# One transposed tile for memory probabilities and the small x and y columns

## The edit

The memory probabilities go to columns 0 to 31 of one tile xyp, x columns to 32 and up, y columns to 64 and up. It is transposed once per iteration, so it holds the small columns of sequence t-1 beside the memory probabilities of t-3. ScalarE copies the transposed tile to xyT[:, 1], and 32 partitions of it, shifted, to xyT[:, 0]. The attended product takes its memory part from xyT[:, 1], last instead of first. ps_m goes, and ps_o takes two banks.

```diff
-    xy = sb("xy", [128, 2, 2, 128], F32R)
+    xyp = sb("xyp", [128, 2, 128], F32R)
-    pm = sb("pm", [128, 2, 128], F32R)
-    pmT = sb("pmT", [128, 256], F32R)
-    ps_m = psum("ps_m", [128, 2, 256])
-    ps_o = psum("ps_o", [128, 2, 256])
+    ps_o = psum("ps_o", [128, 2, 512])
...
@ ScalarE, iteration t
-                wait(act, pm_tr, n)
-                high = pm[:, :, 0:2 * MEM].rearrange("p k (i m) -> p k i m", i=2)
+                act.wait_ge(xy_tr, t)
+                high = xyp[:, :, 0:2 * MEM].rearrange("p k (i m) -> p k i m", i=2)
...
+            if 1 <= t <= B + 2:
+                act.wait_ge(xy_tr, t)
+                wait(act, s_mm, min(t - 1, B))
+                wait(act, pv_mm, t - 3)
+                act.activation(xyT[:, 1, :], ps_t[:, 0, :], ACT.Copy).then_inc(xyT_cp, 1)
             if 0 <= t - 1 < B:
-                n = t - 1
-                act.wait_ge(pt_tr, n + 1)
-                wait(act, s_mm, n)
-                act.activation(ptT[:], ps_m[:, 1, :], ACT.Copy).then_inc(ptT_cp, 1)
-                act.wait_ge(xy_tr, n + 1)
-                act.activation(xyT[:], ps_t[:], ACT.Copy).then_inc(xyT_cp, 1)
+                act.activation(ptT[:], ps_t[:, 1, :], ACT.Copy).then_inc(ptT_cp, 1)
+                act.activation(xyT[Y_AT:Y_AT + 32, 0, :], ps_t[X_AT:X_AT + 32, 0, :], ACT.Copy).then_inc(xT_cp, 1)
...
@ VectorE
-            if 0 <= t - 2 < B:
-                n = t - 2
-                dve.wait_ge(pm_tr, n + 1)
-                wait(dve, pv_mm, n)
-                dve.tensor_copy(pmT[:], ps_m[:, 0, :]).then_inc(pmT_cp, 1)
...
@ TensorE
                 pe.wait_ge(pt_ready, n + 1)
+                wait(pe, xyT_cp, n)
                 wait(pe, ptT_cp, n)
-                wait(pe, pmT_cp, n - 1)
+                wait(pe, xT_cp, n)
...
-                pe.wait_ge(xy_ready, n + 1)
-                wait(pe, xyT_cp, n)
-                for i in range(2):
-                    for k in range(2):
-                        ins = pe.transpose(ps_t[:, i, k * 128:(k + 1) * 128], xy[:, k, i, :].bitcast(F32), ident[:])
+            if 1 <= t <= B + 2:
+                pe.wait_ge(xy_ready, min(t, B))
+                wait(pe, pm_ready, t - 2)
...
+                for k in range(2):
+                    ins = pe.transpose(ps_t[:, 0, k * 128:(k + 1) * 128], xyp[:, k, :].bitcast(F32), ident[:])
                 ins.then_inc(xy_tr, 1)
...
-                pe.wait_ge(pmT_cp, n + 1)
                 pe.wait_ge(probsT_cp, n + 1)
                 wait(pe, h2_ready, n)
                 for k in range(2):
                     q = slice(k * 128, (k + 1) * 128)
-                    pe.matmul(ps_o[:, k, 0:DZ], pmT[:, q], vmem[:], start=True, stop=False)
                     for i in range(2):
-                        ins = pe.matmul(ps_o[:, k, 0:DZ], probsT[:, i, q], v[:, n % 2, i, :], start=False, stop=(i == 1))
+                        pe.matmul(ps_o[:, k, 0:DZ], probsT[:, i, q], v[:, n % 2, i, :], start=(i == 0), stop=False)
+                pe.wait_ge(xyT_cp, t)
+                for k in range(2):
+                    q = slice(k * 128, (k + 1) * 128)
+                    ins = pe.matmul(ps_o[:, k, 0:DZ], xyT[:, 1, q], vmem[:], start=False, stop=True)
                 ins.then_inc(pv_mm, 1)
...
-                pe.wait_ge(pm_ready, n + 1)
+                pe.wait_ge(exp_done, n + 1)
...
-                wait(pe, pmT_cp, n)
-                for k in range(2):
-                    ins = pe.transpose(ps_m[:, 0, k * 128:(k + 1) * 128], pm[:, k, :].bitcast(F32), ident[:])
-                ins.then_inc(pm_tr, 1)
...
+                pe.wait_ge(xT_cp, n + 1)
                 pe.wait_ge(qT_cp, n + 1)
                 pe.wait_ge(v_cp, n + 1)
```

More of the change, by code:

```diff
@@ L53 @@
 TABLE_AT = 2 * DZ
+X_AT, Y_AT = 32, 64
 SPARE = 2 * TB
@@ L205, in attention @@
     xyT_cp = sem("xyT_ready")
+    xT_cp = sem("xT_ready")
     q_mm = sem("q_made")
@@ L216, in attention @@
     probs_tr = sem("probs_transposed")
-    pm_tr = sem("memory_probs_transposed")
     probsT_cp = sem("probsT_ready")
-    pmT_cp = sem("pmT_ready")
     pv_mm = sem("attended_made")
@@ L339, in _ @@
         pool.memset(probs[:], 0.0).then_inc(pool_set, 1)
-        pool.memset(pm[:].bitcast(F32), 0.0).then_inc(pool_set, 1)
-        pool.memset(xy[:].bitcast(F32), 0.0).then_inc(pool_set, 1)
+        pool.memset(xyT[:].bitcast(F32), 0.0).then_inc(pool_set, 1)
+        pool.memset(xyp[:].bitcast(F32), 0.0).then_inc(pool_set, 1)
         pool.wait_ge(pool_set, 7)
         for col in (1, 5, 9, 13):
-            ins = pool.memset(xy[:, :, 1, col:col + 1].bitcast(F32), 1.0)
+            ins = pool.memset(xyp[:, :, Y_AT + col:Y_AT + col + 1].bitcast(F32), 1.0)
         ins.then_inc(pool_set, 1)
@@ L530, in _ @@
         done(dve.tensor_tensor(row_c[:, 130:330], ps_s[:, 1, 138:338], bo_x[:], ALU.add))
-        dve.tensor_tensor(masks[:, 0:1], ident[:, 0:1], ident[:, 2:3], ALU.add)
-        dve.tensor_tensor(masks[:, 1:2], ident[:, 4:5], ident[:, 6:7], ALU.add)
+        dve.tensor_tensor(masks[:, 0:1], ident[:, Y_AT:Y_AT + 1], ident[:, Y_AT + 2:Y_AT + 3], ALU.add)
+        dve.tensor_tensor(masks[:, 1:2], ident[:, Y_AT + 4:Y_AT + 5], ident[:, Y_AT + 6:Y_AT + 7], ALU.add)
         blocks = ident[:, 0:32].rearrange("p (a b m) -> p b a m", b=2, m=MEM)
@@ L546, in _ @@
             for k in range(2):
-                dve.tensor_copy(xy[:, k, 0, 4 * i:4 * i + 4].rearrange("p (i c) -> p i c", i=2),
+                dve.tensor_copy(xyp[:, k, X_AT + 4 * i:X_AT + 4 * i + 4].rearrange("p (i c) -> p i c", i=2),
                                 part[:, 128:130].unsqueeze(1).to_broadcast([128, 2, 2]))
         done(dve.tensor_scalar(small_w[:], row_hi[0][:].bitcast(F32), masks[:, 0:1], None, ALU.mult))
-        for part, mask in ((row_lo[0][:], masks[:, 1:2]), (row_hi[1][:].bitcast(F32), ident[:, 1:2]),
-                           (row_lo[1][:], ident[:, 5:6])):
+        for part, mask in ((row_lo[0][:], masks[:, 1:2]), (row_hi[1][:].bitcast(F32), ident[:, Y_AT + 1:Y_AT + 2]),
+                           (row_lo[1][:], ident[:, Y_AT + 5:Y_AT + 6])):
             dve.wait_ge(set_dve, n_set[0])
@@ L577, in _ @@
                 src = probs[:, :, 0:MEM].unsqueeze(2).to_broadcast([128, 2, 2, MEM])
-                high = pm[:, :, 0:2 * MEM].rearrange("p k (i m) -> p k i m", i=2)
-                low = pm[:, :, 2 * MEM:4 * MEM].rearrange("p k (i m) -> p k i m", i=2)
+                high = xyp[:, :, 0:2 * MEM].rearrange("p k (i m) -> p k i m", i=2)
+                low = xyp[:, :, 2 * MEM:4 * MEM].rearrange("p k (i m) -> p k i m", i=2)
                 dve.tensor_tensor(low, src, high.bitcast(F32), ALU.subtract).then_inc(pm_ready, 1)
@@ L637, in _ @@
                 wait(dve, xy_tr, n)
-                y = xy[:, :, 1, 0:16].rearrange("p k (s i c) -> p k s i c", s=4, i=2)
+                y = xyp[:, :, Y_AT:Y_AT + 16].rearrange("p k (s i c) -> p k s i c", s=4, i=2)
                 dve.tensor_copy(y[:, :, :, 0, 0], r1[:].unsqueeze(2).to_broadcast([128, 2, 4])).then_inc(rhi_ready, 1)
@@ L653, in _ @@
                 dve.wait_ge(uk_ready, n + 1)
-                xs = xy[:, :, 0, 0:8].rearrange("p k (s i c) -> p k s i c", s=2, i=2)
+                xs = xyp[:, :, X_AT:X_AT + 8].rearrange("p k (s i c) -> p k s i c", s=2, i=2)
                 dve.tensor_copy(xs[:, :, 0], uk[:].unsqueeze(2).to_broadcast([128, 2, 2, 2])).then_inc(ukhi_ready, 1)
@@ L750, in _ @@
                 pe.wait_ge(pt_ready, n + 1)
+                wait(pe, xyT_cp, n)
                 wait(pe, ptT_cp, n)
-                wait(pe, pmT_cp, n - 1)
+                wait(pe, xT_cp, n)
                 for k in range(2):
-                    ins = pe.transpose(ps_m[:, 1, k * 128:(k + 1) * 128], pt[:, k, :], ident[:])
+                    ins = pe.transpose(ps_t[:, 1, k * 128:(k + 1) * 128], pt[:, k, :], ident[:])
                 ins.then_inc(pt_tr, 1)
-                pe.wait_ge(xy_ready, n + 1)
-                wait(pe, xyT_cp, n)
-                for i in range(2):
-                    for k in range(2):
-                        ins = pe.transpose(ps_t[:, i, k * 128:(k + 1) * 128], xy[:, k, i, :].bitcast(F32), ident[:])
+            if 1 <= t <= B + 2:
+                pe.wait_ge(xy_ready, min(t, B))
+                wait(pe, pm_ready, t - 2)
+                if t > B:
+                    pe.wait_ge(xyT_cp, t - 1)
+                    pe.wait_ge(ptT_cp, B)
+                    pe.wait_ge(xT_cp, B)
+                for k in range(2):
+                    ins = pe.transpose(ps_t[:, 0, k * 128:(k + 1) * 128], xyp[:, k, :].bitcast(F32), ident[:])
                 ins.then_inc(xy_tr, 1)
```

## What the kernel has to compute

```python
h = patches @ W1.T @ W2.T + b2                       # 255 tokens x 192 per sequence
xn = layernorm(h)
cat = concat([xn, memory])                           # 8 memory rows
q, k, v = cat @ Wq + bq, cat @ Wk + bk, cat @ Wv + bv
att = softmax(q @ k.T * D**-0.5)
att = att * (row < 255)                              # memory rows give no output
h = h + ((att @ v) @ Wo + bo)[:255]
h = h + experts(layernorm(h))                        # top 2 of 8, with a capacity
```

## The kernel as it stood

| what | value |
|---|---|
| time, median of 3 | 1578.31 us (1576.81 to 1578.98) |
| profiled execution | 1579.05 us, span 1577.3 us |
| TensorE matmul busy | 1474.0 us, 93% |
| VectorE busy | 1124.6 us, 71% |
| ScalarE busy | 953.6 us, 60% |
| GpSimd busy | 1149.6 us, 73% |
| TensorE busy, 130 to 490 us | 115.06 + 113.46 + 115.91 of 360 us |
| VectorE busy, 130 to 490 us | 109.08 + 103.26 + 103.34 us |
| first matmul of the experts' hidden layer | after 547 us |

### Profiler output for the unedited kernel

How to read it: one execution, slowest core, us unless ns; L and a number is a source line. 1 busy time by engine, 2 the same in 40 slices (tenths; PEclk the granted TensorE clock), 3 DMA queues, 4 the chain that set the end, 5 groups by cost and what they waited for, 6 DMA issues and landing times.

```text
span 1577.3 us, 31419 instructions
## 1 busy us (share of the span) xinstructions
PE 1474.0 (93%) x9530; PEld 1432.0 (91%) x9530; DVE 1124.6 (71%) x3171; ACT 953.6 (60%) x2067; POOL 1149.6 (73%) x935
## 2 busy tenths in 40 slices
PE   5999999989994199999999999999999999999996
PEld 4899888889894099999999999999999999999996
DVE  3589989878887466666676666766676676666764
ACT  1577777667774056666566665656666566666653
POOL 2027777777777358878888888888888887888885
PEclk8899999999997599999999999999999999999998
DMA  1345776435443234545445445444545444444443
GB/s 41 115 140 116 129 152 128 82 74 94 88 79 75 65 75 92 106 95 103 104 94 104 98 98 107 93 103 94 105 99 99 104 94 103 98 99 106 92 105 48
DMA packets 171977, 153.67 MB, mean 97 GB/s; under 512 B 56498, under 2 KB 148529, under 8 KB 171810
## 3 DMA queue, kind: packets, MB, share of 16 engines
q0 software_dynamic: 60160, 63.58, 25.3%
q1 hardware_dynamic: 111650, 88.08, 21.2%
HBM read 56.90 MB, written 58.49 MB: 73 GB/s over the span
## 4 chain that ended last, share of the span: by engine, by line
PE 64%; issue 0%; DMA 0%; POOL 0%; DVE 0%; ACT 0%; SPq 0%; POOLq 0%
PE ps_hid L1434 31%; PE ps_y L1445 20%; PE ps_y L1447 9%; PE ps_xT L1419 4%; POOL out L1333 0%; DMA xrow<-normalized_tokens,tab 0%; DMA tab<-slot_table 0%; POOL xrow L1321 0%; DVE xmain_lo L1377 0%; ACT xmain_hi L1342 0%; DVE xrest_lo L1378 0%; SPq L1302 0%; DVE yrow L1406 0%; ACT yrow L1371 0%; ACT xrest_hi L1343 0%
## 5 line engine op out<-in xcount | busy, mean ns | idle before, releaser
L1333 POOL DMA_INDIRECT out<-yrow,tab x276 | 438.2, 1588 | 124.7 <-issue 102.0
L1445 PE MATMUL ps_y<-wout,hid_hi 128*128 128x384 f32 x1656 | 483.5, 362 | 0.0
L1321 POOL DMA_INDIRECT xrow<-normalized_tokens,tab x276 | 384.6, 1393 | 101.8 <-issue 72.9
L1398 DVE SCALAR_TENSOR_TENSOR hid_lo<-ps_hid,hid_hi 128x384 fp32r<-128x384 f32 x552 | 307.7, 558 | 198.0 <-ACT hid_hi L1363 198.0
L1447 PE MATMUL ps_y<-wout,hid_lo 128*128 128x192 f32 x1656 | 414.6, 250 | 0.0
L1363 ACT ACTIVATE hid_hi<-ps_hid 128x384 fp32r<-128x384 f32 x552 | 271.7, 492 | 221.9 <-PE ps_hid L1434 221.9
L1447 PEld LDWEIGHTS ps_y<-wout,hid_lo 128*128 128x128 f32 x1656 | 316.4, 191 | 0.0
L1445 PEld LDWEIGHTS ps_y<-wout,hid_hi 128*128 128x128 f32 x1656 | 311.0, 188 | 0.0
L1046 POOL DMA_INDIRECT slot_table<-entry,idx x224 | 226.4, 1011 | 67.5 <-issue 67.3
L1371 ACT ACTIVATE yrow<-ps_y,tab 128x192 f32<-128x192 f32 x276 | 116.5, 422 | 160.1 <-PE ps_y L1447 159.9
L1434 PE MATMUL ps_hid<-xmain_hi,wmain_hi 128*128 128x384 f32 x552 | 187.7, 340 | 2.1 <-DVE xrest_lo L1378 2.1
(11 more groups left out here) (288 smaller groups left out, 2813.8 us busy)
## 6 DMA issues: line engine op xcount, KB each, us to landing
wrest<-wi_rest_all SPq DMA_DIRECT2D x92, 384.0 KB, 3.0
out<-h SPq DMA_DIRECT2D x64, 192.0 KB
normalized_tokens<-xn SPq DMA_DIRECT2D x64, 192.0 KB
p<-in_x SPq DMA_DIRECT2D x127, 64.0 KB
wo_all<-in_L_ffn_wo SPq DMA_DIRECT2D x8, 576.0 KB
xrow<-normalized_tokens,tab POOLq DMA_INDIRECT x276, 3.3
out<-yrow,tab POOLq DMA_INDIRECT x276, 3.6
normalized_tokens<-xn SPq DMA_DIRECT2D x64, 64.0 KB
```

The lines of the kernel that those rows point to most:

```text
L1321: pool.indirect_dma_start(xrow[:, b % 3, j, :], None, xs_dram, bass.IndirectOffsetOnAxis(ap=tab[:, b % 4, j, 0:1].bitcast(I32), axis=0), b ...
L1333: pool.indirect_dma_start(out, bass.IndirectOffsetOnAxis(ap=tab[:, b % 4, j, 0:1].bitcast(I32), axis=0), yrow[:, b % 2, j, :], None, bound ...
L1398: dve.scalar_tensor_tensor(hid[1][:, f, :], ps_h[:, f % 3, 0:TB], 0.0, hid[0][:, f, :].bitcast(F32), ALU.max, ALU.subtract).then_inc(h_lo, 1)
L1445: pe.matmul(ps_y[:, j, 0:2 * D], slots_f[0], wout[:, b % 2, f, :, :].rearrange("p h d -> p (h d)"), start=(f == 0), stop=False)
```

## Forecast, written ahead of the run

Attention loop bound by TensorE in step with a VectorE-ScalarE chain, GpSimd limiting one iteration in four; 12 us plus 3 to 4, less end losses, sum 13 us: 1565 us, 8 times in 10 between 1555 and 1575.

## On the chip

The edit saved 0.88% of the run time.

The kernel after takes 1564.38 us (1563.81 to 1565.41, four runs), the kernel before 1578.64 us (1576.81 to 1579.64) beside it: a ratio of 0.9912, 95% interval 0.9895 to 0.9929, or 14.3 us less. The forecast was 1565 us.

A forecast was written before the change was run, and what follows sets the result against it.

The forecast's parts named there:

- 13 us of gain: Whole kernel: 12 us from 13 groups with table DMAs plus 3 to 4 from 12 earlier iterations, less some loss.
- 0.3 us per iteration in three of four: Attention loop: q about 0.2 us sooner, 0.3 us taken per iteration, except the one in four with GpSimd's larger power.
- in some iterations: Attention loop, VectorE: the removed pmT copy, 0.42 us, was said to stand directly before the peak in some iterations.
- The scores were to gain less than q: Attention loop after q: scores gain less than q's about 0.2 us, also needing v, copied shortly before they start.
- In that one I count nothing.: Attention loop: the one iteration of four that also holds GpSimd's larger power was given no gain.
- where the prediction took 12: Attention loop with table DMAs: 3 x 0.3 us in each of 13 groups is 12 us.
- as it said: Attention loop: the 12 iterations before the table DMAs were to give 3 to 4 us.
- the 13.3 us that ScalarE waits for GpSimd: Attention loop: ScalarE's wait for GpSimd's 50 small powers, nearly all laid on the iteration with the larger power.
- some loss at either end: Ends of the attention loop: an unsized loss taken off the summed gains, leaving 13 us.
- The way to a slower kernel: Attended product's memory part, waiting for xyT, delays q: 0.2 us in 64 iterations, 1591 us; chance of slower 0.06.

## Looking back

### Why the time fell by 14.3 us, and what the prediction had right

The forecast was 1565 us, from 13 us of gain; 14.3 us were measured. That the number came so near is partly luck: the attention loop gave less than the prediction took, its end gave more, and the errors cancelled.

Below, a period is the time between two starts of the peak, the reduction over the scores on VectorE. Periods with routing come in four kinds that repeat with each group of four sequences; the fourth holds GpSimd's larger power. The drain is the time from the last peak to the first expert's weights on ScalarE. q is the matmul that makes the queries.

**The main cause.** The attention loop is held by one engine in one period and by another in the next, and the change relieved three of them: VectorE lost the copy of the transposed memory probabilities, TensorE four transposes, ScalarE half of a copy that stood before q. In the first two kinds of period, and in the third up to period 38, VectorE had no idle time; the copy held it for 0.34 us and these periods became 0.33 us shorter. Moving this one copy to ScalarE in the kernel before, with all six transposes kept, took the kernel from 1579.75 to 1571.70 us, a little more than half of the gain, of which 2.9 us lie in the drain; putting a copy that holds VectorE for 0.21 us back in the kernel after returned 6.6 us. The other part needs two reliefs together: between the peak and q TensorE's work and ScalarE's copies ended within 0.04 us of each other. With the copies alone shortened and reordered the kernel gained 2.4 us (1576.63), of which this mechanism explains less than 1; with the four transposes back in the kernel after it lost 7.2 (1571.54), and with a second copy of ScalarE put in front of q it took 1583.36 us, more than before the change. The parts do not add up to 14.3, as each sets the floor of the others: with VectorE's copy moved alone, the first two kinds fell to 6.48 and 6.49 us, the pace that TensorE and ScalarE set without routing, and only with all three reliefs the first reached 6.26. No kernel has the transposes alone taken out of the kernel before, and none puts the second bank of the attended product's PSUM tile back; the weight loads of that product take 1.55 us before (77.67 to 79.22) and 1.33 + 0.31 after, so the traces show no gain from the bank.

**0.3 us per iteration in three of four.** The prediction took 0.3 us for every iteration but the one with GpSimd's larger power. The size was right (0.24 us without routing, 0.33 in the first three kinds up to period 38, 0.22 in the third after that), its derivation only in part. It came from the stretch between the peak and q, which is what counts without routing; there q came 0.23 us sooner. Where routing runs, most of the loop, the prediction said that VectorE's copy stands directly before the peak "in some iterations" and gave it no term of its own; it was what held two to three kinds of four. The trace of the kernel before had it, in the periods of VectorE that show no idle time. The scores were to gain less than q, since they also wait for v; they gained the same 0.23 us, as v comes with q: 2.41 us from q to the scores, before and after. The two transposes behind q brought nothing.

**"In that one I count nothing."** This is the step that failed. The iteration with GpSimd's larger power did not stay as it was but grew by 0.32 us, from 7.46 to 7.78. GpSimd's row of work, from one small power over the larger one and four table DMAs to the next small power, lasts 8.56 us before and 8.54 after and starts 2.51 us after the peak of the second kind in both kernels; what the third kind gained, the fourth waits. Together they take 14.44 us before and 14.45 after. From period 43 on their medians add up to 13.74 to 13.75 us in every one of the seven kernels with table DMAs, though the third alone ranges from 6.40 to 6.94. A group of four sequences gains 0.72 us in periods 17 to 28 and 0.63 in the mean of all twelve, not 0.9: 7.4 us came from periods 16 to 65 where the prediction took 12, while those before gave 3.6, as it said. A third of the 13.3 us that ScalarE waits for GpSimd, which the prediction laid on the iteration with the larger power, is the one long period 41 (4.4 us). Without the table DMAs the fourth kind gains 0.23 us instead of losing 0.32, and the change is worth 20.1 us. That the row is 8.56 us up to period 38 and 7.85 later stands in one GpSimd instruction, 2.37 us instead of 1.67 while a copy of expert weights runs on VectorE; no run was made on that.

**No term for the drain.** The prediction took "some loss at either end". Instead the drain became 2.9 us shorter: past the last scores TensorE had waited 1.93 us for the memory copy in VectorE's queue of routing steps, and the matmuls behind the wait ran partly at the lower clock. That the copy is the cause is shown by the kernel before with this copy alone on ScalarE: its drain is 48.83 us, where it was 51.73 before and 48.85 after. 0.8 us more lie in the experts' part, which the change does not touch: no run was made on them, and their cause is open.

**The way to a slower kernel.** The prediction feared that the memory part of the attended product, which now waits for this iteration's copy of the transposed tile, would push q back. It did not: its two weight loads start at 78.06 us, while ScalarE still copies the transposed patches until 78.29, and q follows at 78.33. With the four transposes back TensorE was late for it, and q came 0.18 us later.

### What to carry to other kernels

In a loop of several engines, date every iteration by one instruction and set the periods of both kernels side by side, kind by kind; a mean over the stretch hides that one kind is held by VectorE and another by GpSimd. Look for the engine that has no idle time in the whole period; what it is spared arrives one for one, until the next engine's chain or fixed row of work stands in the way. No idle time just before the dated instruction is not enough: with the four transposes back, VectorE had none before the peak of the third kind, but had waited 0.22 us for ScalarE earlier in the same period. Then count an iteration behind such a row not as zero but as giving back what the one before it gained.

### What the runs showed of the hardware

Where VectorE had no idle time, an instruction cost this loop its distance to the next start, not its duration: the copy of 256 columns from PSUM lasts 0.41 us and held the next for 0.34, that from SBUF lasts 0.29 and held it for 0.21, and the periods moved by 0.33 and 0.20.

The SBUF copy of the same 256 columns was 0.12 us shorter than the PSUM copy. The Trainium skill ("VectorE: DVE Perf Modes", Why PSUM operands drop a tier) says that an fp32 operand in PSUM keeps the engine at one element per cycle. The trace agrees in direction.

ScalarE's copy of 32 partitions takes as long as that of 128: 0.373 us and 0.376 us in the mean of 50. The Trainium skill ("VectorE: DVE Perf Modes", The TRN2 errata — SBUF-src ops pay a fixed extra latency per instruction) states a ScalarE cost from PSUM of 172 cycles plus the free size at 1.2 GHz, which makes an estimate of 0.36 us for 256 columns; the trace agrees.

ScalarE's shifted copy, which reads 32 partitions and writes 32 others, stood less close to its neighbours: 0.39 us from start to start on either side, where copies of 128 partitions and the same 256 columns follow in 0.27 us. This is why it cost 0.5 us, not 0.35, when placed in front of q. The destination tile is not the reason: in the kernel before with its copies split, a copy of 128 partitions into the same tile followed the one before it in 0.26 us. Whether it is the shift or the 32 partitions, no run separates.
